# Graph layer and graph attention: another home for late features, another order of the first loads

## What was changed

Features of groups 4 to 7 get a home of their own, `x_late`, in the words of `at` slots 1 and 2, which are first written after those features have been read. The waits ahead of the loads of chunks 2 and 3 go. Group 0's features are loaded ahead of the first weights, and the splits on ScalarE and VectorE change their order with it. The names `EDGES_AT` keep the same three places for the first `edges`. The other branch, not taken with these inputs, loses its waits too.

```diff
...
     LATE_AT = STREAM.index(("natural",) + NATURAL[QT])
     LAST_DEGREE = STREAM.index(("degree", GROUPS - 1, DG - 1))
 
+    EDGES_AT = (5, 6, 7)
     TURN_AT = [("product", 1, DG + 1), ("product", 1, DG + 2), ("product", 1, DG + 3), ("product", 3, 0)]
     INSIDE_AT = [STREAM.index(("degree", DG + 1, 2)), STREAM.index(("natural",) + NATURAL[0])]
 
...
         start = ExitStack()
         sbs = tensors(start)
         sbs("hid_s", [P, RT, 2 * F], F32R)
-        sbs("at_s", [P, AT, GT, CW], F32R)
+        sbs("fill_a", [P, AT * GT * CW - DG * KT * CW], F32)
+        x_late = sbs("x_late", [P, DG, KT * CW], F32)
         w0_hi = sbs("w0_hi", [P, KT, F], F32R)
         w0_lo = sbs("w0_lo", [P, KT, F], F32R)
         sbs("fill_o", [P, DT * QW - 2 * KT * F], F32)
...
             if g < DG:
                 words = xk[:, GT * g:GT * (g + 1), :].rearrange("p t f -> p (t f)")
             else:
-                words = raw_words[:, g * KT * CW:(g + 1) * KT * CW]
+                words = x_late[:, g - DG, :]
             return words.rearrange("p (k w) -> p k w", k=KT)
 
         ident_zeroed = sem("ident_zeroed")
...
         @block.sync
         def _(sp):
             sp.dma_start(table_i[:, 0, :], ptr[None, :]).then_inc(ptr_loaded, 16)
+            sp.dma_start(xt_in(0), x_t[0]).then_inc(xt_loaded[0], 16)
             sp.dma_start(first_in[:], first).then_inc(first_loaded, 16)
-            for g in range(GROUPS):
+            for g in range(1, GROUPS):
                 sp.dma_start(xt_in(g), x_t[g]).then_inc(xt_loaded[g], 16)
             sp.dma_start(second_in[:], second).then_inc(weights_loaded, 16)
             sp.dma_start(bvs[:], bv).then_inc(bv_loaded, 16)
...
                         sp.wait_ge(*load_wait(n))
                         if n - RAW == LAST_DEGREE:
                             sp.wait_ge(half_counted, 1)
-                    elif n >= QT:
-
-                        sp.wait_ge(xt_lo_ready, GROUPS // RAW * (n + 1))
                     slot = raw[:, n % RAW]
                     if n in INSIDE_AT:
                         half = slice(INSIDE_AT.index(n) * DN // 2, (INSIDE_AT.index(n) + 1) * DN // 2)
...
 
         @block.scalar
         def _(act):
-            act.wait_ge(first_loaded, 16)
-            nc.scalar.copy(w0_hi[:], w0f).then_inc(w0_split, 1)
-
             def xt_hi(g):
                 act.wait_ge(xt_loaded[g], 16)
                 if g >= 2:
...
                 nc.scalar.copy(xT_hi[:, g % 2], xt_in(g)).then_inc(xt_hi_ready, 1)
 
             xt_hi(0)
+            act.wait_ge(first_loaded, 16)
+            nc.scalar.copy(w0_hi[:], w0f).then_inc(w0_split, 1)
             xt_hi(1)
 
             def hidden_hi(g):
...
             dve.wait_ge(ptr_step, 3)
             nc.vector.tensor_copy(irregular[:], table[:, 3, 0:1]).then_inc(branch_ready, 1)
 
-            dve.wait_ge(w0_split, 1)
-            tt(w0_lo[:], w0f, w0_hi[:].bitcast(F32), ALU.subtract).then_inc(w0_split, 1)
-
             def xt_lo(g):
                 dve.wait_ge(xt_hi_ready, g + 1)
                 if g >= 2:
...
                 ts(at[:, k % AT], raw[:, n % RAW], 0.0, None, ALU.not_equal).then_inc(at_ready, 1)
 
             xt_lo(0)
+            dve.wait_ge(w0_split, 1)
+            tt(w0_lo[:], w0f, w0_hi[:].bitcast(F32), ALU.subtract).then_inc(w0_split, 1)
             xt_lo(1)
             dve.wait_ge(first_loaded, 16)
             for g in range(GROUPS):
...
                        b0b[:, None, :].to_broadcast((P, 2, F)), ALU.add).then_inc(hsum_ready, 1)
                 if g + 2 < GROUPS:
                     xt_lo(g + 2)
-                if g >= GROUPS - AT:
-
-                    edges(g - GROUPS + AT, g - GROUPS + AT)
+                if g in EDGES_AT:
+
+                    edges(EDGES_AT.index(g), EDGES_AT.index(g))
             dve.wait_ge(weights_loaded, 16)
             tt(bb_in, bq_in, bk_in, ALU.mult).then_inc(weights_products, 1)
```

More of the change, by code:

```diff
@@ L462, in _ @@
                         sp.wait_ge(at_ready, k - RAW + 1)
-                    else:
-                        sp.wait_ge(xt_lo_ready, GROUPS // RAW * (k + 1))
                     sp.dma_start(raw[:, k % RAW], adj_t[k // GROUPS, k % GROUPS]).then_inc(raw_loaded[k % RAW], 16)
```

## The program it belongs to

```python
A = (adj != 0).astype(x.dtype)              # 4096 x 4096
hidden = x @ W + b
x = layernorm(x + A @ hidden / sum(A, axis=0)[:, None])
a = where(mask, (x @ Wq.T + bq) @ (x @ Wk.T + bk).T * scale, 0)
scores = (a + adj + adj) * where(mask, 1, -1e6)
x = layernorm(x + (softmax(scores) * mask) @ (x @ Wv.T + bv))
```

## Baseline

| what | value |
| --- | --- |
| median of 3 runs | 261.16 us (259.83 to 261.7) |
| the profiled execution's own time | 262.56 us |
| its span, slowest core (5) | 260.7 us |
| spans of the eight cores | 255.4 to 260.7 us |
| busy share TensorE / VectorE / ScalarE / GpSimd | 87% / 63% / 57% / 21% |
| moved by DMA | 69.54 MB, mean 267 GB/s |

### Profiler output for the unedited kernel

One profiled execution on the slowest core, in us unless ns is written; L12 is line 12 of the kernel. 1 busy time (PEld: TensorE's weight loads), 2 busy tenths in 40 slices (PEclk: granted clock), 3 DMA queues, 4 the chain that ended last, 5 costly groups with the idle time before them and its releaser, 6 DMA issues.

```text
span 260.7 us, 4013 instructions; the slowest of 8 cores (255.4 to 260.7 us)
## 1 busy us (share of the span) xinstructions
PE 227.2 (87%) x1486; PEld 210.0 (81%) x1486; DVE 165.3 (63%) x295; ACT 149.6 (57%) x375; POOL 55.4 (21%) x58
## 2 busy tenths in 40 slices
PE   7399999999999999999579999999975949898870
PEld 7399888888898888899479999799964849787760
DVE  2358897535553652444349975739698684899484
ACT  2336736935869764699776269133615445967600
POOL 1029999300000000000003210003115300570001
PEclk9779999999999999999979999999998597997795
DMA  6999539999999999999999999999999789800002
GB/s 150 313 305 333 202 138 299 300 315 351 326 334 315 333 313 309 331 343 338 324 337 341 313 328 318 280 320 348 332 273 373 180 222 310 320 5 0 0 8 85
DMA packets 12812, 69.54 MB, mean 267 GB/s; under 512 B 1266, under 2 KB 3442, under 8 KB 5746
## 3 DMA queue, kind: packets, MB, share of 16 engines
q1 hardware_dynamic: 12786, 69.21, 82.1%
HBM read 68.68 MB, written 0.52 MB: 265 GB/s over the span
## 4 chain that ended last, share of the span: by engine, by line
PE 47%; DMA 23%; DVE 17%; ACT 6%; issue 3%; POOL 2%; SPq 0%; DVEq 0%; POOLq 0%; ACTq 0%
DMA raw<-in_adj_t 20%; PE ps L662 14%; PE ps L601 11%; PE ps L674 9%; PE ps L690 7%; PE ps L769 3%; DMA xk<-in_x_t 3%; DVE least L1285 3%; DVE at L1215 2%; ACT counted_edges L1012 2%; DVE xT_lo L1207 2%; DVE own_at L1259 1%; ACT xT_hi L971 1%; DVE raw L1265 1%; POOL hid L504 1%
## 5 line engine op out<-in xcount | busy, mean ns | idle before, releaser
L674 PE MATMUL ps<-hid,at 128*128 128x256 f32 x512 | 64.3, 288 | 5.8 <-DVE at L1215 5.8
L674 PEld LDWEIGHTS ps<-hid,at 128*128 128x128 f32 x512 | 63.3, 196 | 6.7 <-issue 5.2
L1215 DVE TENSOR_SCALAR at<-raw 128x2048 fp32r<-128x2048 f32 x32 | 40.7, 1277 | 32.7 <-DMA raw<-in_adj_t 19.7
L662 PE MATMUL ps<-hid,at 128*128 128x512 f32 x256 | 59.2, 390 | 0.0
L1012 ACT ACTIVATE counted_edges<-raw 128x512 uint8<-128x512 f32 x64 | 39.6, 621 | 28.5 <-DVE raw L1265 28.4
L662 PEld LDWEIGHTS ps<-hid,at 128*128 128x128 f32 x256 | 47.7, 188 | 9.7
L1012 ACT ACTIVATE counted_edges<-at 128x512 uint8<-128x512 f32 x72 | 44.6, 621 | 13.6 <-DVE at L1215 12.7
L541 POOL TENSOR_TENSOR rstd<-xmean,consts 128x4 f32<-128x4 f32 (+1 forms) x5 | 4.0, 802 | 139.8 <-DVE xmean L1308 139.8
L504 POOL TENSOR_TENSOR hid<-hsum,hid 128x512 fp32r<-128x512 f32 x16 | 29.6, 1891 | 16.2 <-ACT hid L980 16.2
L1265 DVE TENSOR_SCALAR raw<-raw 128x2048 f32<-128x2048 f32 (+1 forms) x17 | 19.8, 1162 | 13.8 <-DMA raw<-in_adj_t 13.6
L690 PE MATMUL ps<-hid,own_at 128*128 128x256 f32 x128 | 19.5, 319 | 6.8 <-DVE own_at L1259 6.8
(11 more groups left out here) (187 smaller groups left out, 327.3 us busy)
## 6 DMA issues: line engine op xcount, KB each, us to landing
raw<-in_adj_t SPq DMA_DIRECT2D x49, 1024.0 KB, 9.9
raw<-in_adj_own SPq DMA_DIRECT2D x6, 1024.0 KB, 12.2
xk<-in_x_t SPq DMA_DIRECT2D x4, 512.0 KB, 8.3
raw<-in_x_t SPq DMA_DIRECT2D x4, 512.0 KB, 13.1
sc<-in_adj_own SPq DMA_DIRECT2D x4, 512.0 KB, 9.6
raw<-in_adj_t SPq DMA_DIRECT2D x3, 512.0 KB, 6.6
y<-in_adj_t SPq DMA_DIRECT2D x3, 512.0 KB, 13.0
second_in<-in_second SPq DMA_DIRECT2D x1, 770.0 KB, 15.8
```

The source lines that it names most:

```text
L662: last = nc.tensor.matmul(ps[:, t, :], at[:, k % AT, q, t * P:(t + 1) * P], hid[:, GT * g + q, :], start=first, stop=final)
L674: last = nc.tensor.matmul(ps[:, bank + t // 2, (t % 2) * F:(t % 2 + 1) * F], at[:, k % AT, q, t * P:(t + 1) * P], hid[:, GT * g + q, half ...
L1215: ts(at[:, k % AT], raw[:, n % RAW], 0.0, None, ALU.not_equal).then_inc(at_ready, 1)
```

## Forecast, written ahead of the run

The prediction took the DMA engines to set the pace from 38 us. The stream ends 2 us sooner, half from the earlier hidden stage, some perhaps lost to TensorE: 261.16 - 1.8 = 259.4 us, between 257.0 and 261.3 us.

## Timing with the edit

Change in run time: -0.63%.

The kernel with the change takes 259.50 us in the median of 20 executions, the one before 261.17 us; the ratio is 0.9937 with a 95% interval of 0.9916 to 0.9959, so it is faster by 0.4 to 0.8%, about 1.7 us. One of the 20 executions of each kernel ran at a lowered clock on some cores and took 268 to 272 us; such executions are left out of every ratio here.

What follows compares the result with a forecast made beforehand.

Steps and rivals of the forecast that it cites:

- two terms: Stream's next chunk 2.0 us sooner: half from the hidden stage's earlier start, half from loading chunks 2 and 3 without waits.
- The earlier start: First hidden matmul: shorter splits behind the last load save 1.0 us, so the stage begins near 9.8 instead of 10.82 us.
- the sum: Whole kernel: stream ends 2 us sooner, some perhaps lost where TensorE is last; 261.16 - 1.8 = 259.4 us.
- GpSimd, which paces the later groups of the hidden stage, only moves forward: Later groups of the hidden stage: GpSimd sets their pace and should only move forward with the loads; no separate size.
- The DMA stream would start its next chunk 2 us sooner: Adjacency stream: chunk 4's data begins near 38.0 instead of 40.0 us, and the stream, full from there, ends 2 us sooner.
- the buffer's half: Adjacency stream, 26 to 38 us: chunks 2 and 3 loaded without waiting bring the half of 2.0 us not from the earlier start.
- The way to a slower kernel: Early transfers: longer queue delays features and second weights, hidden stage stalls some 4 us, 264 us; slower by over 1%: 0.05.

## Review

### Why the prediction was right, and where a step of it failed

The forecast was 259.4 us and within 1%; measured were 259.5 us and 0.6% less. The total is right, partly by luck: one of its two terms was worth nothing when tried alone, and the other came out larger than forecast.

**The main cause.** Group 0's features, with their two long splits (1.04 and 1.23 us), are loaded ahead of the first weights, whose splits take 0.62 and 0.69 us. So TensorE starts the hidden stage sooner. On the slowest core before, the chain of waits goes from there through the hidden stage and TensorE's products to 86 us, and on through a slot freed behind TensorE and three loads to 131 us, so what starts sooner at its head is passed on. The order of these loads and splits changed alone gave a ratio of 0.9929 (0.9901 to 0.9956), the full change 0.9937 (0.9916 to 0.9959). With the full change and 6 instead of 12 warm-up matmuls ahead of the hidden stage, so that TensorE entered it at half its pace on seven cores and fell to that pace within 1.2 us on the eighth, the ratio was still 0.9950 (0.9920 to 0.9981): the shorter chain carries the gain, not the clock.

**The earlier start, forecast 1.0 us by the shorter splits behind the last load: right in mechanism, larger in size.** The first hidden matmul moved from 10.07 to 8.56 us in the mean of the cores, 1.5 us. 1.0 us of it is what the sum had, the difference of the splits. The other 0.5 us came from the loads: the forecast had both transfers end where they ended before, but the last one was taken up at 7.08 us in the mean, where it had been 7.63 us. In single executions this landing varies by 2 us from core to core (6.04 to 8.02 us), and over the four profiled executions of each order of loads (whatever the warm-up and the buffer) it was 7.25 us against 7.44 us, the first hidden matmul 8.69 us against 9.88 us. So 1.0 us is shown to be the splits', 1.2 us is what the start gained over all these executions, and most of the further 0.3 us is not shown to come from the change.

**GpSimd, which paces the later groups of the hidden stage, only moves forward: right.** The products with the adjacency started 34.16 us after the beginning in the mean, 2.5 us sooner than before; 1.5 us of that is the start, the rest the four cores whose clock stayed up.

**The DMA stream would start its next chunk 2 us sooner, half of it by the new buffer, and end 2 us sooner: this step failed in the buffer's half.** The forecast read a DMA share near 1.0 from 38 us on as a stream that sets the pace by itself. With the new buffer alone the stream did gain 1.2 us by 40 us on the slowest core, and the kernel took 261.98 us against 261.91 us, ratio 1.0005. TensorE was busy without a break from 38 us to about 127 us (36 to 125 us after the change), and the four slots are freed behind it. A load issued near 93 us waited for such a slot in both kernels and moved only as far as TensorE's own start had (0.40 us against 0.42 us). A busy DMA share said that the queue was filled, not that it was ahead. The wait for a chunk near 125 us, which the stream does set, was 3.95 us before and 3.92 us with the new buffer alone, in the mean of the cores. One thing is left open: the buffer was tried alone only in the old order of loads. In the new order this wait was 3.36 us without the buffer and 2.34 us with it, one profiled execution each, so the stream may gain there; the times do not show it (ratios 0.9929 and 0.9937), but their intervals leave room for 0.7 us.

**The sum came out right because the errors made up for each other:** 1.2 to 1.5 us in place of 1.0 us at the start, and nothing that the times show in place of 1.0 us from the stream. That leaves 1.2 to 1.5 us against 1.8 us forecast; with 1.7 us measured and an interval of 1.1 to 2.2 us, that is as near as can be told.

**The way to a slower kernel** (a longer queue delays features and weights, 264 us) did not come about: the late features landed 13.9 us after their issue (before 13.1 us), the second weights 16.0 us (15.8 us), and the hidden stage did not stall for them: TensorE's longest idle time inside it was 0.5 us on every core, as before.

**What the forecast did not see is the clock.** The start that moved forward shortened TensorE's idle stretch ahead of the hidden stage, to 0.7 to 1.3 us on four cores; these had a granted clock of 1.00 from 8 to 16 us, the others 0.57 to 0.79, part of that stretch at 1.2 GHz, after 2.1 to 3.1 us of idling. The four had spans of 249.6 to 251.7 us, the others 254.3 to 256.9 us. The Trainium skill, TensorE: Matmul & The Clock Gate, Part 1, says that a clock gate holds the idle array at 1.2 GHz and that activity releases it; the trace agrees, since the four cores that idled least entered at 2.4 GHz, and on core 4, which entered at 1.2 GHz, the pairs of matmuls went from 0.43 us apart to 0.23 us at 12.8 us, while it worked. The kept clock did not move the time here, as far as the profiled executions tell: in this one the slowest of the eight cores was one of the others, and so it was with the order of the loads changed alone. With 18 warm-up matmuls in place of 12, all eight cores of the profiled execution kept the clock and the ratio was 0.9897 (0.9880 to 0.9914), another 1.0 us.

What stays open: how much of the clock kept by a longer warm-up could be had in the old order of loads. With 16 and with 21 warm-up matmuls in that order, part of the cores ran at a lowered clock in 15 of 16 executions, for most of the kernel.

### What to carry to other kernels

When two loads must both arrive before the first matmul, put the one with the longer work behind it first: the work behind the last one is what counts. Before crediting an earlier load in a full stream, find the next place where a load waits for a slot, and ask who frees it; if it is the engine on the critical path, the lead ends there. And where the slowest of several cores is timed, a gain that only some cores get is worth nothing until the last one has it too.

### What the runs showed of the hardware

- TensorE's clock at the start of the hidden stage hung on how long it had idled, by a microsecond or two: after the change the four cores that idled 0.7 to 1.3 us kept it, the four that idled 2.1 to 3.1 us did not. The length alone did not decide it: with 16 warm-up matmuls in the old order, core 0 lost the clock after idling 1.84 us, while cores 1 and 5 of the same execution kept it after 2.18 and 2.40 us.
- The granted clock of a stretch can be 1.00 while the array runs at half pace: with 6 warm-up matmuls the record said 1.00 from 8 to 12 us on seven cores, and matmul pairs started every 0.43 us, against 0.23 us later, from 12.4 to 13.7 us on by core. The spacing of the matmuls is the surer reading early in a trace.
- A longer warm-up in the old order of loads (16 or 21 matmuls in place of 12) went with a lowered clock on a part or all of the cores in 15 of 16 executions, and 270 to 273 us; in the profiled ones two cores were granted 0.81 from 16 to some 160 us. With 12 matmuls it was one execution in 17 on each of the same two chips; with 18 matmuls in the new order it was one in five. Why the warm-up does this is not shown. The Trainium skill, TensorE: Matmul & The Clock Gate, Part 1, states a peak-current limit that takes a whole die to 13/16 of the clock once three of its cores run dense matmuls. The level agrees (13/16 = 0.8125, the rows show 0.81), but here, in the profiled executions with 12 matmuls, all eight cores ran the same products at 0.97 to 1.00 from 40 to 105 us, and in some executions two cores of a die were lowered and two were not.
